# Layer 1's attention on pairs of heads in 64-row halves of the array, in a two-layer transformer kernel

## The chip, the cores and the metric

The kernel runs on the 8 cores of one Trainium2 chip. All cores run the same program on their own data, without exchange. The metric is the device time in microseconds of the slowest core, and a kernel's time is the median of its runs.

## The reference

Input x is 4 sequences of 512 tokens with 128 channels. Two layers follow one another, each of the form x = x + attention(norm(x)) * silu(experts(norm(x))). Layer 0 has 16 heads of 8 channels, a global token and a block mask, and 8 gated experts of which 2 are used. Layer 1 is what the change touches:

```python
# layer 1, attention: 16 heads of 64 channels
qkv = (x @ w_qkv.T).reshape(b, t, dh, 3, h).transpose(3, 0, 4, 1, 2)
q, k, v = qkv[0], qkv[1], qkv[2]
scores = einsum('bhid,bhjd->bhij', q, k) * dh ** -0.5
rel = arange(t)[None, :] - arange(t)[:, None] + (t - 1)
scores = scores + rel_bias[rel].transpose(2, 0, 1)[None]
out = einsum('bhij,bhjd->bhid', softmax(scores), v)
attention = out.transpose(0, 2, 1, 3).reshape(b, t, h * dh) @ w_out.T
# layer 1, experts: 15 routed ones, 3 used, and a shared one
probs = softmax(xt @ router_W + router_b)          # the top 3 weights make cw
routed = sum over e of cw[:, e] * (relu(xt @ eW1[e] + eb1[e]) @ eW2[e] + eb2[e])
x = x + attention * silu(shared + routed)
```

## The kernel before, in words

Two cores share a sequence. Each computes layer 0 for all 512 tokens, and layer 1 for its own 256 query tokens against all 512 keys. The tokens are arranged so that a core's own 256 come first. Every product that needs fp32 precision is split into fp16 parts: a high part (ScalarE copies the fp32 result from PSUM to fp16) and a low part (VectorE or GpSimd subtracts the high part from the fp32 value); `three_passes` (L113 to L116) multiplies high by high, low by high and high by low into one PSUM region. PSUM is one tensor `bank` of 8 banks of 512 fp32 columns.

Each engine has a program written out by hand in the order in which it issues (the blocks in `layer1`), and waits on counting semaphores; nothing is reordered. The work around the change is all of layer 1's loop. It has 18 slots n, one per head and two to drain, and in a slot several heads are at different steps.

- `tensor_project` (L113 to L116 on `late_h`, `late_l`): queries and keys of one head, 128 output rows (64 for q, 64 for k) by 512 tokens.
- `scalar_high` (L1048, L1050) writes the high parts to rows 0 to 63 of `q1` and rows 64 to 127 of `k1`; `vector_split` copies each to the other half (L1057, L1061) and subtracts to get the low parts (L1058, L1062). So one 128-row product computes high times high and low times high together, and a second one (`k2`, `q2`) the rest.
- `tensor_scores` (L1071, bias L1073) gives scores [own queries x 512 keys] for the maximum, `vector_maximum` (L1081) reduces one block of 128 queries over 512 keys, `tensor_row` (L1093) turns the two columns of maxima into a negative row, and `vector_row` (L1099) puts it into row 0 of `q2`, against a row of ones in `k2`.
- `tensor_transposed` (L1111, L1112, bias L1115): scores transposed, keys on the partitions, less the maximum, two of four key chunks per call.
- `scalar_exp` (L1124, twice per head, 128x512) and `scalar_high_p` (L1132, 128x1024) on ScalarE, `gpsimd_low` (L1139) on GpSimd.
- `tensor_weighted` (L1162, L1164, L1166): 24 products of 65 or 64 columns with the values; the 65th column sums the weights. `vector_normalise` (L1172, L1174) divides.
- Experts: one of the 16 per slot, two slots behind: `scalar_split` (L1203), `gpsimd_split` (L1207), `tensor_up` (L113 to L116 on `e_wh`, `e_wl`), `scalar_relu` (L1223), `tensor_down` (L1236, fp32), `vector_accumulate` (L1248).
- Values: `tensor_values`, eight products of 512 columns (4 token blocks by 2 halves of the heads), `scalar_values` (L1494), `vector_values` (L1428). Four stand ahead of the loop, and two each in slots 0 and 1.
- Router: logits ahead of the loop, `vector_top` (L247 to L257) in slot 0, its transpose on TensorE (L263) and its bias product (L273) in slot 2.
- Every second slot two finished heads are transposed (`tensor_turn`, L1345), split (L1530, L1433), and later multiplied with the output weights (`tensor_out`, L1356 to L1358). Then `update` (L729 to L743) closes the layer.

In the profile L449 and L514 are layer 0's score products on 32 of 128 rows (two heads beside each other), L470 and L474 its maxima, L527 its exp, L123 a filler product that keeps TensorE busy.

## Time and profile before

| | us |
|---|---|
| median of 3 runs (lowest, highest) | 229.75 (228.22, 248.36) |
| the profiled execution | 230.69 |
| its span on the slowest core (core 4) | 228.9 |
| spans of the other cores | 221.5 to 227.4 |
| TensorE busy | 194.4 (85%) |
| VectorE busy | 173.4 (76%) |
| ScalarE busy | 132.1 (58%) |
| GpSimd busy | 95.6 (42%) |

The profile is of one execution on the slowest core. Times in its rows are microseconds from the span's start. PE is TensorE (PEld its weight loads, which overlap), DVE VectorE, ACT ScalarE, POOL GpSimd. A matmul's reported end is modelled and includes its way through the array, so the pace of matmuls is read from start to start. Layer 1 runs from about 127 us to the end, its loop from about 140.

### The profile page before, as it was taken

The numbers are of one execution on the slowest core, as the hardware profiler recorded it, in microseconds if no ns is written. First come the engines' busy times: TensorE is split into PE (matmuls) and PEld (weight loads), VectorE is DVE, ScalarE is ACT, GpSimd is POOL, SyncE is SP. The second block draws the span as 40 slices with busy tenths as digits, with TensorE's granted clock in tenths as the row PEclk, the third lists the DMA queues.
The fourth block names the chain that finished last, engine by engine and source line by source line (L and its number), as shares of the span: only waits on it lengthen the run. The fifth ranks groups of instructions, "written<-read, shape, count | busy, mean of one in ns | idle before, by whom it ended". The sixth has DMA issues, their size and how long they took to land. (4 is left out here: it accounts for less than half of the span.)

```text
span 228.9 us, 4531 instructions; the slowest of 8 cores (221.5 to 228.9 us)
## 1 busy us (share of the span) xinstructions
PE 194.4 (85%) x1663; PEld 115.2 (50%) x1663; DVE 173.4 (76%) x411; ACT 132.1 (58%) x241; POOL 95.6 (42%) x114
## 2 busy tenths in 40 slices
PE   7399985979796797869878787939999999999991
PEld 2125111334452554545266433526777877887891
DVE  0825797658878878956786659997799999999464
ACT  4033333466765776666652045935778887887930
POOL 7650210153726454562540360430466456546720
PEclk9855555578999999988999999985999999999999
DMA  6958971001120301000000460000000000000000
GB/s 117 314 170 213 232 153 48 19 27 51 45 69 23 74 22 46 25 24 17 10 0 0 109 261 0 1 3 0 0 4 3 0 3 0 3 0 4 4 0 23
DMA packets 11589, 12.11 MB, mean 53 GB/s; under 512 B 616, under 2 KB 9624, under 8 KB 11440
## 3 DMA queue, kind: packets, MB, share of 16 engines
q1 hardware_dynamic: 11424, 11.55, 19.2%
q10 hardware_dynamic: 144, 0.28, 0.4%
q8 instruction: 13, 0.21, 0.4%
q14 instruction: 8, 0.07, 0.1%
HBM read 11.66 MB, written 0.17 MB: 52 GB/s over the span
## 5 line engine op out<-in xcount | busy, mean ns | idle before, releaser
L1139 POOL TENSOR_TENSOR a_pl<-a_p,a_ph 128x1024 f16<-128x1024 f32 (+1 forms) x16 | 33.1, 2069 | 33.4 <-ACT a_ph L1132 33.4
L669 POOL TENSOR_TENSOR e_hid<-e_th,e_up 128x512 f32<-128x512 f32 x15 | 19.6, 1304 | 20.2 <-issue 13.7
L1124 ACT ACTIVATE a_p<-bank 128x512 f32<-128x512 f32 x32 | 19.1, 598 | 14.7 <-PE bank L1112 13.9
L527 ACT ACTIVATE a_pt<-bank 128x1024 f32<-128x1024 f32 (+2 forms) x24 | 21.1, 880 | 10.2 <-PE bank L514 10.2
L1696 POOL TENSOR_TENSOR late_l<-w_late,late_h 128x256 f16<-128x256 f32 x16 | 11.4, 713 | 25.9 <-ACT late_h L1687 25.8
L1081 DVE TENSOR_REDUCE a_mx<-bank 128x1 f16<-128x512 f32 x32 | 20.5, 685 | 0.1
L474 DVE TENSOR_REDUCE a_top<-bank 128x2 f16<-128x384 f32 (+2 forms) x24 | 19.0, 823 | 1.6 <-PE bank L449 1.6
L644 ACT ACTIVATE e_up<-bank,e_upb 128x512 f32<-128x512 f32 x16 | 11.0, 687 | 12.1 <-PE bank L116 12.1
L1111 PE MATMUL bank<-a_q,a_k 128*128 128x256 f16 x64 | 17.1, 282 | 0.0
L1112 PE MATMUL bank<-a_q,a_k 128*128 128x256 f16 x64 | 17.1, 282 | 0.0
L1132 ACT ACTIVATE a_ph<-a_p 128x1024 f16<-128x1024 f32 x16 | 16.9, 1054 | 0.4
L609 POOL TENSOR_TENSOR w_gul<-w_gu,w_guh 128x512 f16<-128x512 f32 x8 | 9.2, 1156 | 17.9 <-ACT w_guh L605 17.9
L635 DVE TENSOR_SCALAR e_gate<-bank,more 128x512 f32<-128x512 f32 x16 | 11.9, 744 | 5.8 <-PE bank L116 5.7
L696 PEld LDWEIGHTS bank<-w_down,e_hid 128*128 128x128 f32 x128 | 15.5, 192 | 1.0
L696 PE MATMUL bank<-w_down,e_hid 128*128 128x128 f32 x128 | 15.6, 275 | 0.0
L113 PE MATMUL bank<-xh,w_guh 128*128 128x512 f16 x32 | 14.2, 443 | 0.8 <-DVE e_gate L635 0.8
L1071 PE MATMUL bank<-a_k,a_q 128*128 128x512 f16 x32 | 10.9, 395 | 4.4 <-DVE a_k L1062 4.4
L114 PE MATMUL bank<-xh,w_gul 128*128 128x512 f16 x32 | 14.2, 443 | 0.0
L449 PE MATMUL bank<-k,q 32*128 32x192 f16 (+3 forms) x64 | 11.0, 386 | 3.7 <-DVE a_tile L470 2.5
L116 PE MATMUL bank<-xl,w_guh 128*128 128x512 f16 x32 | 14.1, 442 | 0.0
L123 PE MATMUL bank<-idle 128*128 128x512 f16 x40 | 12.2, 459 | 2.2 <-POOL idle L977 1.3
L1162 PE MATMUL bank<-v_parts,a_pl 128*128 128x65 f16 x128 | 13.4, 193 | 0.1
(207 smaller groups left out, 551.5 us busy)
## 6 DMA issues: line engine op xcount, KB each, us to landing
han<-rb_scratch SPq DMA_DIRECT2D x3, 1024.0 KB, 10.9
w_gu<-in_gu SPq DMA_DIRECT2D x8, 256.0 KB, 5.3
w_late<-in_late SPq DMA_DIRECT2D x16, 128.0 KB, 2.1
w_e<-in_e SPq DMA_DIRECT2D x4, 512.0 KB, 8.2
w_down<-in_down SPq DMA_DIRECT2D x1, 1024.0 KB, 10.8
more<-in_more SPq DMA_DIRECT2D x1, 553.0 KB, 7.2
first<-in_first ACTq DMA_DIRECT2D x1, 269.5 KB, 3.7
x<-in_x SPq DMA_DIRECT2D x1, 256.0 KB, 4.9
```

The costliest lines, as they stand in the source:

```text
L113: nc.tensor.matmul(out, wh, xh, start=not begun, stop=False)
L114: nc.tensor.matmul(out, wl, xh, start=False, stop=False)
L474: ins = nc.vector.reduce_max(top[:, g % 2, i, 64 * pair:64 * pair + 64:32], smax[:, :, at:at + SEEN[i]], AXX)
L527: nc.scalar.activation(pt[:, c % 3, 2 * pair:2 * pair + 2, 0:w], st[:, :, 0:w], ACT.Exp, scale=scale).then_inc(s["exp_done"], 1)
L669: nc.gpsimd.tensor_tensor(hid[:, u % 4, :], th[:, u % 3, :], up[:, u % 3, :], ALU.mult).then_inc(s["hid_done"], 1)
L696: ins = nc.tensor.matmul(out[:, i * C:(i + 1) * C], hid[:, (2 * e + half) % 4, i * P:(i + 1) * P], w["down"][:, e, half, :], start=half == ...
L1081: nc.vector.reduce_max(mx[:, h % 2, i:i + 1], smax[:, i, :], AXX).then_inc(s["max_taken"], 1)
L1111: nc.tensor.matmul(ob, k2[:, h % 3, keys], q2[:, h % 3, :], start=True, stop=False)
L1112: ins = nc.tensor.matmul(ob, k1[:, h % 3, keys], q1[:, h % 3, :], start=False, stop=old < 0)
L1124: nc.scalar.activation(p32[:, h % 2, 2 * u:2 * u + 2, :], st[:, u, :].rearrange("p (c n) -> p c n", c=2), ACT.Exp).then_inc(s["exp_done"], 1)
L1132: nc.scalar.activation(ph[:, h % 2], p32[:, h % 2], ACT.Copy).then_inc(s["hi_ready"], 1)
L1139: nc.gpsimd.tensor_tensor(pl[:, h % 2, some], p32[:, h % 2, some], ph[:, h % 2, some], ALU.subtract).then_inc(s["lo_ready"], 1)
```

## The change

The unit is now a pair of heads p (8 of them), and the loop has 17 ticks t = 2p + u. Keys of two heads are made by one projection of 128 rows by 512 tokens, queries of two heads by one of 128 rows by the core's own 256 tokens. A head's 64 channels lie in rows 0 to 63 or 64 to 127, and the score products read only those rows, so the two heads of a pair stand beside each other in the array. No copies between the halves are made. A tick takes half of the keys (transposed scores) or half of the queries (maxima) for both heads: one reduce_max over 128x2x512, one exp over 128x1024. The row of negative maxima comes in through a product of its own with a matrix `row0` that has ones in rows 0 and 64, built by GpSimd in layer 0. The matrix of maxima has 128 columns (mostly zero), so the row product uses the whole array. Low parts of queries and keys are arrays of their own. Experts go in pairs, all eight value products stand ahead of the loop, and the router's transpose and bias product are in tick 0. The weight layout in DRAM follows, with the same sizes.

The diff, cut:

```diff
+            nc.gpsimd.memset(k["row0"][:], 0.0).then_inc(g["row0_ready"], 1)
+            pool.wait_ge(g["row0_ready"], 1)
+            for j in range(2):
+                nc.gpsimd.memset(k["row0"][j * D1:j * D1 + 1], 1.0).then_inc(g["row0_ready"], 1)
...
+    def vector_keys(dve, p):
+        dve.wait_ge(s["k_high"], p + 1)
+        nc.vector.tensor_tensor(kl[:, p % 3, :], keys, kh[:, p % 3, :], ALU.subtract
+                                ).then_inc(s["k_done"], 1)
...
-    def tensor_scores(pe, h, i):
+    def tensor_maxima(pe, t):
...
+        for j in range(2):
+            nc.tensor.matmul(smax[:, j, :], qh[head_rows(j), p % 3, i * P:(i + 1) * P],
+                             kh[head_rows(j), p % 3, :], start=True, stop=False)
+        for j in range(2):
+            ins = nc.tensor.matmul(smax[:, j, OLD:OLD + (i + 1) * P], k["anti16"],
+                                   han[:, 2, 2 * p + j, (1 - i) * P:2 * P], start=False, stop=True)
...
+    def vector_maxima(dve, t):
+        p, i = divmod(t, 2)
+        dve.wait_ge(s["smax_ready"], t + 1)
...
+        nc.vector.reduce_max(mx[:, p % 2, i, 0:P:D1], smax[:], AXX).then_inc(s["max_taken"], 1)
+
+    def tensor_row(pe, p):
+
+
+        pe.wait_ge(s["max_taken"], 2 * p + 2)
+        pe.wait_ge(s["k_done"], min(p + 2, H // 2) if p else 1)
...
+    def tensor_transposed(pe, t):
...
+        if t >= 1:
+            pe.wait_ge(s["exp_done"], t)
+        for j in range(2):
+            nc.tensor.matmul(st[:, j, :].rearrange("p (c n) -> p c n", c=2), k["row0"][head_rows(j), :],
+                             negs[head_rows(j), p % 2, :].unsqueeze(1).to_broadcast([D1, 2, OWN]),
+                             start=True, stop=False)
+        for c in range(2):
+            at = (2 * u + c) * P
+            for a, b in ((kh, qh), (kh, ql), (kl, qh)):
+                for j in range(2):
+                    ins = nc.tensor.matmul(st[:, j, c * OWN:(c + 1) * OWN],
+                                           a[head_rows(j), p % 3, at:at + P],
+                                           b[head_rows(j), p % 3, :], start=False,
+                                           stop=u == 0 and c == 1 and a is kl)
+        if u == 1:
+            for c in range(2):
+                for part in range(2):
+                    for j in range(2):
+                        ins = nc.tensor.matmul(st[:, j, c * OWN + c * P:(c + 1) * OWN],
...
+    def scalar_exp(act, t):
+        act.wait_ge(s["st_ready"], t + 1)
...
+        nc.scalar.activation(p32[:, t % 2], st[:], ACT.Exp).then_inc(s["exp_done"], 1)
```

TensorE's and ScalarE's new loops:

```diff
+            pe.wait_ge(g["v_done"], VU)
+            for t in range(TICKS + 1):
+                p, u = divmod(t, 2)
+                if t + 2 < TICKS:
+                    att["tensor_maxima"](pe, t + 2)
+                if t < TICKS:
+                    att["tensor_transposed"](pe, t)
+                if u == 0 and p + 2 < NK:
+                    if turn_at(t - 1) is not None:
+                        pe.wait_ge(g["zl_ready"], turn_at(t - 1) + 1)
+                    att["tensor_keys"](pe, p + 2)
+                if u == 1:
+                    if p + 1 < NK:
+                        att["tensor_row"](pe, p + 1)
+                    if p + 2 < NK:
...
+                        att["tensor_queries"](pe, p + 2)
+                    moe["tensor_up"](pe, p)
+                    if turn_at(t) is not None:
+                        tensor_turn(pe, turn_at(t))
+                if t == 0:
                     route["tensor_turn"](pe)
...
                     route["tensor_bias"](pe)
+                if u == 0 and p >= 1:
+                    moe["tensor_down"](pe, p - 1)
+                if t == TICKS - 1:
+                    tensor_out(pe, 0, NK // 2)
+                if t == TICKS:
+                    tensor_out(pe, NK // 2, NK - 1)
+                if t >= 1:
+                    att["tensor_weighted"](pe, t - 1)
+            tensor_turn(pe, NK - 1)
+            tensor_out(pe, NK - 1, NK)
...
+            for t in range(TICKS + 1):
+                p, u = divmod(t, 2)
+                if t < TICKS:
+                    att["scalar_exp"](act, t)
+                    att["scalar_high_p"](act, t)
+                if u == 0 and p + 2 < NK:
+                    att["scalar_keys"](act, p + 2)
```

VectorE in the loop, the instructions of one head before (keys and queries of the head after next as L1057 to L1062, maxima of the next head as L1081, the row as L1099, normalise as L1172 and L1174, an expert as L1248):

```order
L1081 TENSOR_REDUCE a_mx<-bank 128x1 [waits a1_row_ready,a1_smax_ready]
L1081 TENSOR_REDUCE a_mx<-bank 128x1 [waits a1_smax_ready]
L1248 SCALAR_TENSOR_TENSOR acc<-bank,cw,acc 128x128 [waits g1_cw_ready,g1_acc_ready,e1_down_done]
L1248 SCALAR_TENSOR_TENSOR acc<-bank,cw,acc 128x128
L1057 COPY a_q<-a_q 64x256 [waits a1_q_high]
L1058 SCALAR_TENSOR_TENSOR a_q<-bank,a_q 64x256
L1061 COPY a_k<-a_k 64x512 [waits a1_k_high]
L1062 TENSOR_TENSOR a_k<-bank,a_k 64x512
L1099 CAST a_q<-bank 1x256 [waits a1_row_ready]
L1172 RECIPROCAL a_r<-bank 128x2 [waits a1_pv_done]
```

The maxima of a head stand first, ahead of everything that waits for ScalarE. The new order, both ticks of pair 2 (maxima L1102, keys' low part L1071, experts L1280, normalise L1201 and L1203, row L1118, queries' low part L1076, output split L1467):

```order
L1102 TENSOR_REDUCE a_mx<-bank 128x2 [waits a1_row_ready,a1_smax_ready]
L1071 TENSOR_TENSOR a_kl<-bank,a_kh 128x512 [waits a1_k_high]
L1280 SCALAR_TENSOR_TENSOR acc<-bank,cw,acc 128x128 [waits e1_accumulated,e1_down_done]
L1280 SCALAR_TENSOR_TENSOR acc<-bank,cw,acc 128x128
L1280 SCALAR_TENSOR_TENSOR acc<-bank,cw,acc 128x128 [waits l1_chain]
L1280 SCALAR_TENSOR_TENSOR acc<-bank,cw,acc 128x128
L1201 RECIPROCAL a_r<-bank 128x4 [waits a1_pv_done]
L1203 TENSOR_TENSOR z<-bank,a_r 128x2x2x64 [waits a1_r_ready]
L1102 TENSOR_REDUCE a_mx<-bank 128x2 [waits a1_smax_ready]
L1118 CAST a_negs<-bank 128x256 [waits a1_st_ready,a1_row_ready]
L1076 SCALAR_TENSOR_TENSOR a_ql<-bank,a_qh 128x256 [waits a1_q_high]
L1467 TENSOR_TENSOR o_zl<-bank,o_zh 128x256 [waits l1_zh_ready]
```

The second tick's maxima (the second L1102 row) now stand behind the keys' low part, the four accumulations and the normalisation.

TensorE near the loop's start, before, in slot 1 (projection L113 to L116 on `xh,late_h`, transposed scores L1111, L1112 and L1115, values L113 to L116 on `late_h,xh`):

```order
L113 MATMUL bank<-xh,late_h 128x512 [waits a1_qk_split]
L114 MATMUL bank<-xh,late_l 128x512
L116 MATMUL bank<-xl,late_h 128x512
L1111 MATMUL bank<-a_q,a_k 128x256 [waits a1_exp_done]
L1112 MATMUL bank<-a_q,a_k 128x256
L1115 MATMUL bank<-han,moved 128x256 x2
L1111 MATMUL bank<-a_q,a_k 128x256
L1112 MATMUL bank<-a_q,a_k 128x256
L1115 MATMUL bank<-han,moved 128x128 x2
L113 MATMUL bank<-late_h,xh 128x512 [waits l1_v_done]
L114 MATMUL bank<-late_h,xl 128x512
L116 MATMUL bank<-late_l,xh 128x512
```

The value products stand inside the slots, and the router's products come only in slot 2. After, the end of tick 0 (scores L1137, keys of pair 2 as L113 to L116, router L263 and L273) and the start of tick 1 (maxima L1088):

```order
L1137 MATMUL bank<-a_qh,a_kh 128x256 x2
L1137 MATMUL bank<-a_ql,a_kh 128x256 x2
L1137 MATMUL bank<-a_qh,a_kl 128x256 x2
L113 MATMUL bank<-xh,late_h 128x512 [waits a1_row_kept,a1_k_done]
L114 MATMUL bank<-xh,late_l 128x512
L116 MATMUL bank<-xl,late_h 128x512
L263 MATMUL bank<-first,cw 16x128 [waits g1_cw_ready]
L263 MATMUL bank<-first,cw 16x128
L273 MATMUL bank<-rows,g_cts 128x128 [waits g1_cts_ready]
L273 MATMUL bank<-rows,g_cts 128x128
L1088 MATMUL bank<-a_kh,a_qh 128x512 [waits a1_max_taken]
```

No value product is in the loop any more (it opens with a wait for all eight value parts, as the diff shows), and the router's wait for `g1_cw_ready` stands behind the keys of tick 0, ahead of all of tick 1.

## Rows read from the trace of the kernel before

**Rows 1.** busy us (x instructions) of PE, PEld, DVE, ACT, POOL; PEclk; DMA; GB/s

```profile
60.00:80.00 20.00, 16.61 (x148) 9.24 (x148) 16.82 (x35) 13.34 (x22) 10.06 (x10) 1.00 0.20 54
154.00:160.00 6.00, 6.00 (x36) 3.71 (x37) 4.75 (x11) 2.77 (x7) 0.43 (x1) 0.54 0.00 0
180.00:200.00 20.00, 20.00 (x236) 15.76 (x234) 19.48 (x53) 16.89 (x34) 11.92 (x10) 1.00 0.01 2
```

**Rows 2.** timeline of TensorE, one head: start us, duration us, engine, line

```profile
179.20 0.38 PE L1071 MATMUL bank<-a_k,a_q 128*128 128x512 f16 x1
...
180.23 0.38 PE L113 MATMUL bank<-xh,late_h 128*128 128x512 f16 x1
...
180.88 0.27 PE L1111 MATMUL bank<-a_q,a_k 128*128 128x256 f16 x1
...
181.97 0.19 PE L1162 MATMUL bank<-v_parts,a_pl 128*128 128x65 f16 x1
...
182.81 0.27 PE L1093 MATMUL bank<-moved,a_mx 128*1 128x128 f16 x2
183.01 0.71 PE L1236 MATMUL bank<-w_e,e_hid 128*128 128x128 f32 x4
183.56 0.38 PE L1071 MATMUL bank<-a_k,a_q 128*128 128x512 f16 x1
```

**Rows 3.** timeline of TensorE, in brackets idle time before and what ended it

```profile
79.52 0.39 PE L494 MATMUL bank<-q,moved 128*128 128x512 f16 x1 [1.35 <-DVE a_top L485]
...
153.98 0.61 PE L1071 MATMUL bank<-a_k,a_q 128*128 128x512 f16 x1 [2.93 <-DVE a_k L1062]
```

**Rows 4.** timeline of VectorE, start of layer 1's loop

```profile
133.02 0.69 DVE L158 TENSOR_TENSOR xl<-bank,xh 128x512 f16<-128x512 f32 x1 [1.48 <-ACT xh L186]
...
147.41 1.17 DVE L249 TENSOR_TENSOR g_row<-g_e,g_red 128x30 f32<-128x30 f32 x1
...
149.33 0.19 DVE L257 TENSOR_TENSOR cw<-g_row,g_rest 128x30 f32<-128x30 f32 x1
...
151.32 1.89 DVE L1061 COPY a_k<-a_k 64x512 f16<-64x512 f16 x1
```

**Rows 5.** VectorE's groups by form: busy us, mean ns, idle before

```profile
L1062 DVE TENSOR_TENSOR a_k<-bank,a_k 64x512 f16<-64x512 f32 x16 | 11.1, 695 | 0.2
L470 DVE TENSOR_REDUCE a_tile<-bank 128x2 f32<-128x1024 f32 x8 | 9.8, 1221 | 4.9 <-PE bank L449 4.9
L1248 DVE SCALAR_TENSOR_TENSOR acc<-bank,cw,acc 128x128 f32<-128x128 f32 x32 | 9.6, 341 | 0.1
...
L1061 DVE COPY a_k<-a_k 64x512 f16<-64x512 f16 x16 | 6.2, 390 | 0.3
```

**Rows 6.** timeline of GpSimd, starts of layer 0 and layer 1

```profile
7.36 1.65 POOL L167 TENSOR_TENSOR n_rstd<-n_var,n_power 128x4 f32<-128x4 f32 x1 [2.76 <-DVE n_var L148]
...
146.40 2.14 POOL L1139 TENSOR_TENSOR a_pl<-a_p,a_ph 128x1024 f16<-128x1024 f32 x1 [4.48 <-ACT a_ph L1132]
...
150.95 2.12 POOL L1139 TENSOR_TENSOR a_pl<-a_p,a_ph 128x1024 f16<-128x1024 f32 x1 [2.02 <-ACT a_ph L1132]
```

**Rows 7.** timeline of TensorE in layer 0, whole array and 32 rows

```profile
63.69 0.38 PE L116 MATMUL bank<-xl,w_guh 128*128 128x512 f16 x1
64.01 0.36 PE L449 MATMUL bank<-k,q 32*128 32x448 f16 x2
...
64.44 0.39 PE L514 MATMUL bank<-a_qm,k 32*128 32x512 f16 x2
```

**Rows 8.** ScalarE's groups by form, whole span

```profile
L1132 ACT ACTIVATE a_ph<-a_p 128x1024 f16<-128x1024 f32 x16 | 16.9, 1054 | 0.4
L1050 ACT ACTIVATE a_k<-bank 64x512 f16<-64x512 f32 x16 | 9.5, 592 | 0.4
L527 ACT ACTIVATE a_pt<-bank 128x1024 f32<-128x1024 f32 x8 | 8.1, 1017 | 0.7 <-PE bank L514 0.7
```

**Rows 9.** timeline of VectorE, its last operation

```profile
226.18 0.43 DVE L743 TENSOR_TENSOR own<-own,u_gated 128x256 f32<-128x256 f32 x1
```

More of the change, by code:

```diff
@@ new lines, in scalar_keys, with scalar_queries @@
+    def scalar_keys(act, p):
+        act.wait_ge(s["k_made"], p + 1)
+        if p >= 3:
+            act.wait_ge(s["st_ready"], 2 * (p - 2))
+        nc.scalar.activation(kh[:, p % 3, :], keys, ACT.Copy).then_inc(s["k_high"], 1)
+    def scalar_queries(act, p):
+        act.wait_ge(s["q_made"], p + 1)
+        if p >= 3:
+            act.wait_ge(s["st_ready"], 2 * (p - 2))
+        nc.scalar.activation(qh[:, p % 3, :], queries, ACT.Copy, scale=scale
+                             ).then_inc(s["q_high"], 1)
@@ new lines, in scalar_relu, with tensor_down @@
+    def scalar_relu(act, q):
+        act.wait_ge(s["a_ready"], q + 1)
+        if q >= 1:
+            act.wait_ge(s["down_done"], q)
+        for b in range(2):
+            e = 2 * q + b
+            ins = nc.scalar.activation(hid[:, b, :], inner[:, b, :], ACT.Relu,
+                                       bias=w["e1_b"][:, e:e + 1])
+        ins.then_inc(s["hid_done"], 1)
+    def tensor_down(pe, q):
+        pe.wait_ge(s["hid_done"], q + 1)
+        for b in range(2):
+            for t in range(NO):
+                ins = nc.tensor.matmul(out[:, b, t, :], hid[:, b, t * P:(t + 1) * P],
+                                       w["e1"][:, 2 * q + b, 1], start=True, stop=True)
@@ L1245, in vector_accumulate @@
         else:
-            dve.wait_ge(s["accumulated"], e)
-        for t in range(NO):
-            ins = nc.vector.scalar_tensor_tensor(acc[:, t, :], outs[e][:, t, :],
-                                                 cw[:, t, e:e + 1], acc[:, t, :], ALU.mult, ALU.add)
+            dve.wait_ge(s["accumulated"], q)
+        for b in range(2):
+            for t in range(NO):
+                e = 2 * q + b
+                ins = nc.vector.scalar_tensor_tensor(acc[:, t, :], out[:, b, t, :],
+                                                     cw[:, t, e:e + 1], acc[:, t, :], ALU.mult,
+                                                     ALU.add)
+            if b == 0:
+                link(ins)
         ins.then_inc(s["accumulated"], 1)
@@ L1606, in program @@
         for part, t in (("h", late_h), ("l", late_l)):
[L1607 to L1608 removed]
+            pairs = t.rearrange("p (c b) n -> p c b n", b=2)
+            w["q" + part], w["k" + part] = pairs[:, :, 0, 0:P], pairs[:, :, 0, P:]
+            w["v" + part], w["out" + part] = pairs[:, :, 1, 0:P], pairs[:, :, 1, P:]
         more_at = columns(MORE_COLS)
```

558 lines of the change are left out of this document (237 added, 321 removed).

## The prediction

> **What bounds the kernel now.** I read the table of stretches first, then TensorE's timeline of one head in layer 1, then the rows of layer 0 that use part of the array, then the idle places in layer 1 and who ends them.
>
> In layer 1's loop TensorE shows no idle time at all, at the full granted clock of 1.00, and VectorE is nearly full beside it (19.48 of 20 us) [rows 1]. One head costs TensorE 4.36 us (179.20 to 183.56) [rows 2]; on every second head two transposes of 0.23 come with it. A pair of heads is so 8.95 us. The starts in these rows give the prices: a projection of three times 512 columns runs from 180.23 to 180.88, so 512 columns cost 0.216 us, and 256 and 128 columns half and a quarter of it (0.109, 0.055); the 24 products of 65 or 64 columns cost 0.745 (0.84 from 181.97 to 182.81, less a change of 0.10, below); one expert's second product 0.55 (183.01 to 183.56). TensorE is the bound there, and VectorE follows closely.
>
> At the loop's start it is otherwise. TensorE sits idle 2.93 us before 153.98 [rows 3]. VectorE had been held: its copy of 64x512 took 1.89 us (mean 0.39) and ended at 153.21, just after GpSimd's 128x1024 operation [rows 4, 5, 6]. The clock then averages 0.54 over 154 to 160 [rows 1], so it stood at 0.50 (1.2 GHz in place of 2.4) for some 5.5 us.
>
> **What the change does to TensorE's work.** Per pair: keys 0.65, queries 0.33 (two heads at once); maxima twice 0.22 with bias 0.11 and 0.22; transposed scores twice 0.87 (0.22 for the row of negative maxima, six pairs of 256 columns by 0.109) and their bias 0.66; row 0.11; weighted 1.49; experts 0.65 and 1.10; transposes 0.22. Sum 7.7 us.
>
> This takes two products in different 64-row halves as one in time. The trace has it for 32 rows only: two of 512 columns last 0.39 us where one of 512 lasts 0.38 [rows 7]. Not side by side would be 2.18 us more per pair; I take the nearest row, side by side.
>
> Changing the part of the array in use costs too. L116 starts at 63.69 and the 32-row pair at 64.01, 0.32 later where 0.216 is the pace: 0.10 for the change [rows 7]. A tick of the new loop has four changes (into halves for the maxima, out for their bias, in for the scores, out again), so eight per pair, 0.8 us. The old 128x1 row product has two per head, into its form and back (183.01 less 182.81 is 0.20 where the two products need 0.11, so the way back costs 0.09) [rows 2], and they go. Bounds: 0 and 0.8 us; I take 0.8. The Trainium skill, page TensorEngine Tiling (Array Packing), section Tiling Modes, says that a change of mode, not of tile, drains the engine. By that rule the 64-row halves pay as the 32-row ones do; without it the time would be that of the rival "no drain" below.
>
> TensorE's work is then 8.53 us per pair against 8.95. That alone would be a gain of 0.4 per pair.
>
> **What VectorE gains and where it is late.** Its two copies (the larger 0.39 [rows 5]) and half of its subtractions go, some 20 us in all. But its order is new. In an even tick stand: maxima, keys' low part, four accumulations, normalise; only then come the odd tick's maxima, and TensorE's row product waits for these, in front of all that follows. Take an even tick that starts at 0:
> - TensorE: changes, maxima, bias and scores end at 1.50; keys to 2.25, experts' second product to 3.35, weighted to 4.10.
> - ScalarE: a matmul's result is seen some 0.2 us after its last start plus its columns, so exp of 128x1024 runs 1.70 to 2.72 (1.02), the high part to 3.80 (1.05), keys' high part 3.71 to 4.30 (0.59) [rows 8].
> - VectorE: keys' low part 4.33 to 5.02 (0.69), accumulations 4.94 to 6.17 (two by two 0.60, with a link between), normalise to about 6.70, odd maxima 6.62 to 7.84 (1.22 for 128x1024) [rows 5].
> - TensorE: the odd tick's own work reaches the row product at 4.10+2.37 = 6.47, but it may start at 7.90. It stands idle 1.43 us. After it: row 0.11, queries 0.33, experts 0.65, transposes 0.22, weighted 0.75 = 2.06. Next pair at 9.96. (An operation that waits for nothing starts some 0.08 us before the reported end of the one ahead of it, as the two accumulations of 0.34 in 0.60 show; a wait for another engine adds 0.03 to 0.06.)
>
> So a pair costs 9.96 us, 1.0 more than before. No other engine is full then: ScalarE has some 6.8 us and GpSimd 4.9. This holds for pairs 1 to 5. Pair 0 has the router in place of the accumulations. Pair 6 has no keys or queries any more: 8.53-0.98+0.2 = 7.75.
>
> **The start of layer 1.** All eight value products now come before the loop, and the loop waits for all eight low parts. VectorE's list from its input's low part (L158, end 133.71) [rows 4] to there: two key parts 1.38, eight value parts 5.2, two maxima 2.4, two query parts 0.8, a row 0.4, three router operations 0.55, together 10.8 us (128x512 from PSUM by L1062's row, 128x256 by some 0.4, the maxima by L470's, all less the overlap) [rows 5], and waits for ScalarE and TensorE of 1.1 (first keys), 0.2 (second maxima), 0.4 (row), 0.6 (second keys). That is 146.85; TensorE has issued its last value product at 144.2 and waits 2.65.
>
> In tick 0 TensorE then does maxima, scores and keys of pair 2 to 149.1 and stands before the router's transpose. VectorE reaches the router's sums only after the keys' low part: scores at 148.35, exp 148.55, high part to 150.66, keys' high part 151.15, low part 151.87. Its L249 waited for GpSimd before (1.17 us, to 148.58, with GpSimd's end at 148.54) [rows 4, 6]; GpSimd's first low part now runs 150.73 to 152.86, so L249 ends at 152.9, and what stands behind it takes 0.94 (to 149.52, as the row of L257 ends). The transpose starts at 153.9: 4.8 us idle. The Trainium skill, page SBUF — State Buffer, section SBUF: two separate sides, says that the port pair of VectorE and GpSimd is an exclusive lock, also for a VectorE operation with two SBUF inputs against a GpSimd read. The rows agree with it for L249; without a lock the transpose would start some 0.6 us earlier.
>
> After the idle time I let the clock read 0.50 for 5.5 us, as behind the idle time before 153.98 [rows 1, 3]. Turn, bias and ScalarE's copy end at 155.6; the odd tick (4.2 us of work) gets 1.9 us done by 159.4 and ends at 161.7.
>
> **The end.** Pair 7 and what follows: even tick 2.9; odd tick with half of the output products 4.65; wait for ScalarE's relu 0.65; 1.10; output 1.0; weighted 0.75; wait for VectorE's accumulations, gate and normalise 1.2; last turn, its two copies and products 1.7; two closing operations 1.2: 15.2 us. The output DMA starts behind the last operation, which before ended at 226.6 of 228.9 [rows 9]. POOL's new presets in layer 0 (some 0.6 us) lie in its 2.76 us of idle time before L167 [rows 6].
>
> **Sum.** 161.7 + 5 x 9.96 + 7.75 + 15.2 = 234.45; the output DMA and what follows add 2.3 as before, so the span is 236.7 against 228.9: 7.8 us more. The profiled execution took 230.69, 0.9 above the median of the runs. On the median: 229.75 + 7.8 = 237.5 us.
>
> **Rivals.**
> - *TensorE alone sets the pace.* If the odd maxima are in time (VectorE finds shorter ways than these rows), pairs cost 8.53: 237.5 - 5 x 1.43 - 0.2 = 230.2. For it: VectorE's sum is only 6.1 us per pair. Against it: the order, which makes a chain of that sum with ScalarE's.
> - *VectorE keeps ahead everywhere, so the change is faster.* Place: the waits for value parts, for the router and for the odd maxima. It decides when the odd maxima end before 6.47 after the pair's start and the router's weights are there when tick 0's keys are issued. Then layer 1 is TensorE's work: the loop starts near 144.4, pair 0 takes 9.3, five pairs 42.7, and 7.5, 15.2 and 2.3 follow: span 221.4, time 222. For it: the two copies that GpSimd held up go, and with them the 2.93 us and the low clock. Against it: keys' low part still stands before the router on VectorE.
> - *No drain between halves and whole.* The chain is 0.3 shorter per pair and the other pairs 0.5 to 1: 234.4.
> - *Halves take turns.* TensorE needs 2.18 more per pair, of which the chain hides half: 1.08 x 5, and some 6 in the other pairs: 249. Against it stand rows 7.
> - *The clock falls once more*, after the idle 2.65 before the loop: 5.5 us at half cost 2.75: 240.3. Idle times of 1.4 in each pair should not do it: layer 0 has one of 1.35 before 79.52, and the clock stays at 1.00 [rows 1, 3].
>
> **Chances.** Forecast 0.50, TensorE alone 0.17, faster everywhere 0.07, no drain 0.10, clock once more 0.10, halves in turn 0.06. Range 230 to 243: it leaves out the faster and the turn-taking case and some of the rest. About 2% can be told from no change, that is below 225.2 or above 234.3: faster 0.07, same 0.24 (230.2, half of the no-drain case and a little of the forecast), slower 0.69.
>
> **What would show it.** Right: in the loop an idle time of some 1.4 us before the row products ended by VectorE's maxima, pairs 10 us apart; 2 to 3 us idle before the loop and 4 to 5 before L263's matmul, with the clock at 0.50 behind it; two 64-row products of 512 columns in 0.4 us; 0.1 between halves and whole. Wrong: pairs 8.5 apart, or a loop that starts before 145.

## The result, and the profile after

| | before | after |
|---|---|---|
| median of 4 runs each, side by side (lowest, highest) | 230.43 us (228.22, 248.36) | 239.9 us (238.01, 252.39) |
| ratio, 95% interval | | 1.0429 [1.0321, 1.0537] |
| the profiled execution, its span | 230.69, 228.9 us | 238.01, 236.1 us |
| TensorE, VectorE busy | 194.4, 173.4 us | 188.1, 148.9 us |

The change makes the kernel 9.5 us slower, with 6 us less work on TensorE and 24 less on VectorE. (In some executions of every kernel a few cores had a lower mean clock and took some per cent longer; the ratios, here and below, leave such executions out, the medians do not.)

Rows are of the slowest core of a run's profiled execution where nothing else is said; for the kernel after that is core 4. Its page begins so: the busy time of each engine, and the granted clock in 40 slices of 5.9 us.

```profile
PE 188.1 (80%) x1743; PEld 108.5 (46%) x1743; DVE 148.9 (63%) x323; ACT 122.5 (52%) x201; POOL 92.6 (39%) x107
...
PEclk9755796579999999999999998559999999999998
```

The stretches of [rows 1], now:

```profile
60.00:80.00 20.00, 16.61 (x152) 9.26 (x155) 16.82 (x36) 13.67 (x23) 10.27 (x11) 1.00 0.17 55
154.00:160.00 6.00, 6.00 (x41) 3.59 (x41) 2.08 (x3) 1.61 (x2) 0.00 (x0) 0.54 0.01 3
180.00:200.00 20.00, 17.01 (x234) 12.58 (x233) 11.93 (x25) 12.88 (x20) 9.86 (x7) 1.00 0.01 2
```

Layer 0 is as it was (16.61 and 16.82 us in its stretch). In layer 1's loop TensorE fell from 20.00 to 17.01 of 20 us and VectorE from 19.48 to 11.93: no engine is full any more. Work was removed from both, and waiting came in its place.

The length of layer 1 is the measure in what follows: from the start of the first high part of its input (ScalarE, L186, second time) to the end of the span, per core. It leaves out what layer 0 does to the start, which here was 2.1 us earlier than in the profiled execution of before:

```profile
130.26 0.60 ACT L186 ACTIVATE xh<-bank 128x512 f16<-128x512 f32 x1 [8.70 <-PE bank L181]
```

The same operation stood at 132.39 before. Layer 1 was so 228.9 - 132.4 = 96.5 us long on core 4 and is 236.1 - 130.3 = 105.8: 9.3 more. On the other seven cores before had 95.5; the median over cores is 95.5 before and 105.8 after.

**The loop.** TensorE's timeline, idle time before an operation and what ended it in brackets:

```profile
144.61 0.39 PE L1088 MATMUL bank<-a_kh,a_qh 64*128 64x512 f16 x2 [2.39 <-DVE v_parts L1462]
...
151.75 0.60 PE L263 MATMUL bank<-first,cw 128*16 128x128 f32 x2 [4.00 <-DVE cw L257]
152.81 1.22 PE L273 MATMUL bank<-rows,g_cts 16*128 16x128 f32 x4 [0.46 <-ACT g_cts L268]
...
160.84 0.39 PE L1088 MATMUL bank<-a_kh,a_qh 64*128 64x512 f16 x2
...
178.70 0.28 PE L1110 MATMUL bank<-moved,a_mx 128*128 128x128 f16 x2 [1.50 <-DVE a_mx L1102]
...
180.85 0.39 PE L1088 MATMUL bank<-a_kh,a_qh 64*128 64x512 f16 x2
181.18 0.29 PE L1091 MATMUL bank<-han,moved 128*128 128x128 f16 x2
181.39 0.39 PE L1130 MATMUL bank<-a_negs,row 64*128 64x512 f16 x2
181.62 0.27 PE L1137 MATMUL bank<-a_qh,a_kh 64*128 64x256 f16 x2
...
190.86 0.39 PE L1088 MATMUL bank<-a_kh,a_qh 64*128 64x512 f16 x2
```

Even ticks start at 160.84, 170.85, 180.85, 190.86, 200.86 and 210.87: a pair takes 10.0 us, where two heads took 8.95. Each pair waits 1.5 us at the row product (L1110), ended by VectorE's maxima. Two 64-row products of 512 columns take the time of one: behind those of L1130 the next ones start 0.23 later (181.39 to 181.62), where 512 columns are 0.22. Behind those of L1088 the whole array is used next, and its product starts 0.33 later (181.18), so 0.11 goes to the change.

VectorE in one pair, beside ScalarE's three operations ahead of it:

```profile
182.48 1.02 ACT L1154 ACTIVATE a_p<-bank 128x1024 f32<-128x1024 f32 x1 [0.84 <-PE bank L1137]
183.53 1.06 ACT L1160 ACTIVATE a_ph<-a_p 128x1024 f16<-128x1024 f32 x1
184.50 0.58 ACT L1060 ACTIVATE a_kh<-bank 128x512 f16<-128x512 f32 x1
```

```profile
185.11 0.69 DVE L1071 TENSOR_TENSOR a_kl<-bank,a_kh 128x512 f16<-128x512 f32 x1 [2.38 <-ACT a_kh L1060]
185.72 1.25 DVE L1280 SCALAR_TENSOR_TENSOR acc<-bank,cw,acc 128x128 f32<-128x128 f32 x4
186.88 0.17 DVE L1201 RECIPROCAL a_r<-bank 128x4 f32<-128x4 f32 x1
187.08 0.42 DVE L1203 TENSOR_TENSOR z<-bank,a_r 128x256 f32<-128x256 f32 x1
187.43 1.22 DVE L1102 TENSOR_REDUCE a_mx<-bank 128x2 f16<-128x1024 f32 x1
```

VectorE does nothing for 2.38 us, until ScalarE's high part of the keys is there, and then five entries without a gap; the odd tick's maxima, which TensorE waits for, are the last. From the pair's start at 180.85 they end at 188.65, 7.80 later.

**The loop's start.** TensorE's projection behind the 2.39 us of idle time, and VectorE's and GpSimd's rows at the router:

```profile
146.29 0.61 PE L113 MATMUL bank<-xh,late_h 128*128 128x512 f16 x1
...
159.18 0.42 PE L114 MATMUL bank<-xh,e_wl 128*128 128x256 f16 x1
...
159.58 0.27 PE L113 MATMUL bank<-xh,e_wh 128*128 128x256 f16 x1
```

```profile
149.02 0.69 DVE L1071 TENSOR_TENSOR a_kl<-bank,a_kh 128x512 f16<-128x512 f32 x1 [2.54 <-ACT a_kh L1060]
...
150.04 0.71 DVE L249 TENSOR_TENSOR g_row<-g_e,g_red 128x30 f32<-128x30 f32 x1
```

```profile
148.58 2.12 POOL L1167 TENSOR_TENSOR a_pl<-a_p,a_ph 128x1024 f16<-128x1024 f32 x1 [7.51 <-ACT a_ph L1160]
```

A product of 512 columns that takes 0.38 at full clock takes 0.61 from 146.29 on, and the granted clock is 0.50 for 146 to 150 and for 150 to 155. It was back at 159.5. VectorE's L249 ends at 150.75, just behind GpSimd's operation (150.70), as in [rows 4, 6].

Not every core did this. Behind the same idle time of 2.39 us the clock stayed at 1.00 on cores 2, 3 and 6 of this execution until shortly before the router's product. Core 2, whose L186 stands at 127.62:

```profile
143.49 0.39 PE L113 MATMUL bank<-xh,late_h 128*128 128x512 f16 x1
...
148.95 0.59 PE L263 MATMUL bank<-first,cw 128*16 128x128 f32 x2 [4.64 <-DVE cw L257]
...
157.43 0.39 PE L1088 MATMUL bank<-a_kh,a_qh 64*128 64x512 f16 x2 [0.69 <-issue]
```

Its pair 1 starts 29.8 us behind L186, core 4's 30.6, and layer 1 took 105.2 us on these three cores, 105.8 to 106.4 on the other five. So the earlier fall cost 0.8 us up to pair 1. Of the 64 cores of the eight kernels here that keep this idle time (after, n2, n3, n4, n7, n8, n9 and n11), the clock fell behind it on 60.

### The profile page after: what moved, and what is told of

Its sections match the earlier page's. It is cut to its first block and busy times, and to the rows that moved or that the text cites. A ratio compares the mean times of both kernels' runs of the same rounds, so it can differ in the third digit from the quotient of the medians.

```text
span 236.1 us, 4483 instructions; the slowest of 8 cores (231.7 to 236.1 us)
## 1 busy us (share of the span) xinstructions
PE 188.1 (80%) x1743; PEld 108.5 (46%) x1743; DVE 148.9 (63%) x323; ACT 122.5 (52%) x201; POOL 92.6 (39%) x107
## 5 line engine op out<-in xcount | busy, mean ns | idle before, releaser
L1154 ACT ACTIVATE a_p<-bank 128x1024 f32<-128x1024 f32 x16 | 16.4, 1024 | 27.8 <-PE bank L1145 20.2
L1102 DVE TENSOR_REDUCE a_mx<-bank 128x2 f16<-128x1024 f32 x16 | 19.6, 1225 | 3.8 <-PE bank L1091 3.8
L1071 DVE TENSOR_TENSOR a_kl<-bank,a_kh 128x512 f16<-128x512 f32 x8 | 5.5, 691 | 16.2 <-ACT a_kh L1060 16.2
L449 PE MATMUL bank<-k,q 32*128 32x192 f16 (+3 forms) x64 | 10.0, 353 | 5.5 <-DVE a_tile L470 2.3
L113 PE MATMUL bank<-xh,w_guh 128*128 128x512 f16 x32 | 13.6, 426 | 0.8 <-DVE e_gate L635 0.8
L114 PE MATMUL bank<-xh,w_gul 128*128 128x512 f16 x32 | 13.7, 427 | 0.0
L116 PE MATMUL bank<-xl,w_guh 128*128 128x512 f16 x32 | 13.7, 427 | 0.0
L1193 PE MATMUL bank<-v_parts,a_ph 128*128 128x64 f16 x128 | 13.4, 195 | 0.0
L1195 PE MATMUL bank<-v_parts,a_ph 128*128 128x65 f16 x128 | 13.4, 192 | 0.0
```

The costliest lines, as they stand in the source:

```text
L113: nc.tensor.matmul(out, wh, xh, start=not begun, stop=False)
L114: nc.tensor.matmul(out, wl, xh, start=False, stop=False)
L116: return nc.tensor.matmul(out, wh, xl, start=False, stop=True)
L1102: nc.vector.reduce_max(mx[:, p % 2, i, 0:P:D1], smax[:], AXX).then_inc(s["max_taken"], 1)
L1154: nc.scalar.activation(p32[:, t % 2], st[:], ACT.Exp).then_inc(s["exp_done"], 1)
```

## The experiments

The theory: in the loop the order of VectorE's even tick makes a chain from TensorE's scores over ScalarE to the odd maxima, which costs 1.5 us a pair; at the loop's start two waits, for the values' low parts and for the router's weights, cost the rest, partly through the clock. Rivals: the array's halves do not really run side by side or cost more at each change; or the gap at L1110 would be filled by another wait once it is gone. All kernels are the one after with the edit shown; "period" is the distance of even ticks in pairs 1 to 5.

**The normalisation of the pair ahead behind the odd maxima (n1_norm).**

```diff
+                if u == 1 and p >= 1:
+                    att["vector_normalise"](dve, p - 1)
                 if u == 0 and p + 2 < NK:
                     att["vector_keys"](dve, p + 2)
...
-                    att["vector_normalise"](dve, p - 1)
+                        att["vector_normalise"](dve, p - 1)
```

> The kernel after, with one move on VectorE: the normalisation of a pair stands behind the odd tick's maxima in place of ahead of them. Theory ORDER (VectorE's queue makes the odd maxima, and so TensorE's row product, late): the chain of an even tick gets shorter by recip and multiply, some 0.55 us; the idle time before the row products falls from 1.49 to 0.9 to 1.0, pairs stand 9.45 apart in place of 10.0, and the time falls by 2.5 to 3 us. Rival HALVES (what is lost is lost on TensorE, in the changes between halves and whole array): pairs stay 10.0 apart and the time stays within 0.5 us.

243.38 us over all four executions, 236.60 and 237.23 in the two that the ratio of 1.0374 [1.0228, 1.0520] uses. Layer 1 took 103.0 to 103.2 us on the four cores that had kept their clock (2.7 less). On one of them, core 3, the period was 9.46 and the wait 0.95:

```profile
163.44 0.28 PE L1110 MATMUL bank<-moved,a_mx 128*128 128x128 f16 x2 [0.95 <-DVE a_mx L1102]
```

The normalisation takes 0.55 us ahead of the maxima (186.88 to 187.43 above), and 0.55 went from the wait and from the period.

**The accumulations moved too (n2_both).** With n1_norm's edit, VectorE's even tick is maxima (even), accumulate, keys' low part, maxima (odd), normalise.

```diff
+                if u == 0 and 1 <= p < NK:
+                    moe["vector_accumulate"](dve, p - 1, link)
                 if u == 0 and p + 2 < NK:
                     att["vector_keys"](dve, p + 2)
...
-                if u == 0 and p >= 1:
+                if t == TICKS:
                     moe["vector_accumulate"](dve, p - 1, link)
...
```

> The kernel after, with VectorE's even tick reordered: maxima, accumulations, keys' low part, then the odd maxima, then normalise. Theory ORDER: accumulations 3.6 to 4.8 after the pair's start, keys' low part to 5.4, odd maxima to 6.6, the row product at 6.65 against 6.47 of TensorE's own: idle time 0.2 in place of 1.49, pairs 8.6 to 8.7 apart, time 6 to 8 us less. Rival HALVES: no gain. Rival SCALAR (ScalarE or GpSimd set the pace): pairs get no shorter than about 9.5.

234.19 us, ratio 1.0252 [1.0122, 1.0382], layer 1 100.3 us (5.6 less), period 8.88, where 6 to 8 us less and 8.6 to 8.7 were expected. VectorE now accumulates in the time in which it waited for ScalarE, and the wait that the trace marked at L1110 is gone. But a new one of 0.35 stands ahead of the even tick.

```profile
167.12 0.28 PE L1110 MATMUL bank<-moved,a_mx 128*128 128x128 f16 x2
169.68 0.39 PE L1088 MATMUL bank<-a_kh,a_qh 64*128 64x512 f16 x2 [0.35 <-issue]
```

```profile
168.25 1.06 ACT L1160 ACTIVATE a_ph<-a_p 128x1024 f16<-128x1024 f32 x1
169.22 0.37 ACT L1066 ACTIVATE a_qh<-bank 128x256 f16<-128x256 f32 x1
```

The trace names no releaser; the maxima need the queries' high part (L1066), which ended at 169.59, 0.09 ahead of them. n9_both_act below tests this.

**ScalarE's high part of the keys ahead of that of the probabilities (n3_actkeys).**

```diff
                     att["scalar_exp"](act, t)
-                    att["scalar_high_p"](act, t)
                 if u == 0 and p + 2 < NK:
                     att["scalar_keys"](act, p + 2)
+                if t < TICKS:
+                    att["scalar_high_p"](act, t)
```

> The kernel after, with one move on ScalarE: in even ticks the keys' high part stands ahead of the high part of the weights in place of behind it. Theory ORDER: the keys' high part is ready 1.0 us earlier, the whole chain behind it shifts by that, idle time before the row product 0.45 to 0.5, pairs 9.0 apart, time 4.5 to 5.5 us less. If the chain did not run through ScalarE (only VectorE's own sum decides), nothing changes.

Ratio 1.0270 [1.0167, 1.0373], layer 1 101.6 us (4.2 less), period 8.92, wait 0.41:

```profile
169.54 0.28 PE L1110 MATMUL bank<-moved,a_mx 128*128 128x128 f16 x2 [0.41 <-DVE a_mx L1102]
```

The wait fell by 1.09, the high part's 1.06 that was taken out of the chain. So the chain runs through ScalarE as well as VectorE: either end of it may be shortened, and the same wait answers.

**The router's choice on VectorE ahead of the loop (n4_router).**

```diff
+            route["vector_top"](dve, link)
             for t in range(TICKS + 1):
...
-                    route["vector_top"](dve, link)
```

> The kernel after, with the router's top-3 operations on VectorE moved from tick 0 (behind the keys' low part) to a place ahead of the loop. Theory START: the 4.0 us idle before L263's product go, the loop's first pair ends 4 to 5 us earlier, and the time falls by 4 to 5 us (more where the clock then comes back earlier). Rival CLOCK (the idle time is only moved to the next wait): under 2 us.

239.5 us (234.75 to 244.27); the runs do not give a ratio with an interval, so its layer 1 and its rows have to do. Layer 1 was 102.4 us: 3.5 less, short of the 4 to 5 expected. On three cores it took 100.2 to 100.5; there the clock was back some 7 us sooner (149.9 on core 3, 156.3 on core 0, whose layer began 0.7 earlier). The 4.00 us ahead of L263 are gone, the period and its wait of 1.50 are as in after:

```profile
146.52 0.61 PE L113 MATMUL bank<-xh,late_h 128*128 128x512 f16 x1
149.53 1.22 PE L273 MATMUL bank<-rows,g_cts 16*128 16x128 f32 x4 [1.12 <-ACT g_cts L268]
```

The projection at 146.52 is again at half clock; the 2.39 us ahead of the loop stood before it as in after, and the wait for the router's copy (L268) grew from 0.46 to 1.12.

**The wait for the values' low parts split (n13_values).** Six of eight before the first scores, all before the router's transpose.

```diff
-            pe.wait_ge(g["v_done"], VU)
             for t in range(TICKS + 1):
...
+                if t == 0:
+                    pe.wait_ge(g["v_done"], NT + 2)
...
                 if t == 0:
+                    pe.wait_ge(g["v_done"], VU)
                     route["tensor_turn"](pe)
```

> Only the wait for the values' low parts is split: six of eight before the first scores, all eight before the router's transpose. If the 2.4 us of idle time ahead of the loop is what lowered the clock from about 146 on, the first keys in the loop (L113 at 512 columns) keep their pace of 0.22 us, the clock is at half only behind the router's idle time for some 5.5 us, and layer 1 is shorter by that wait (some 2 us, as VectorE's first keys' low part comes earlier) and by 1.3 of clock: layer 1 some 102.5 us long in place of 105.8. Rival: the clock falls at that place for another reason (the thin work of the loop's start), and the low clock lasts as long as before: 103.8 to 104. Second rival: the router's idle time is set by VectorE's whole list, and the wait is merely moved to the router: layer 1 within 0.5 of 105.8.

237.1 us, ratio 1.0343 [1.0287, 1.0399], layer 1 103.75 us (2.1 less).

```profile
144.56 0.39 PE L1130 MATMUL bank<-a_negs,row 64*128 64x512 f16 x2 [0.38 <-DVE v_parts L1464]
145.54 0.39 PE L113 MATMUL bank<-xh,late_h 128*128 128x512 f16 x1
151.10 0.59 PE L263 MATMUL bank<-first,cw 128*16 128x128 f32 x2 [4.73 <-DVE cw L257]
...
160.00 0.39 PE L1088 MATMUL bank<-a_kh,a_qh 64*128 64x512 f16 x2 [0.69 <-issue]
```

The projection at 145.54 keeps its 0.39: without the 2.39 us of idle time the clock does not fall there on any of the eight cores, where with it it fell on 60 of 64, so that idle time was what let it fall. The clock is then at half only behind the 4.73, from 151.1 to some 157.2. But layer 1's length is that of the rival, 103.8, not 102.5: the router came 2.1 us earlier (19.4 behind L186 in place of 21.5), which is all that was gained, and what the better clock gave TensorE in the odd tick stood again as 0.69 ahead of pair 1, as it does on core 2 of after. There, too, the queries' high part (ScalarE's L1066, 159.53 to 159.90) ended just before the maxima's start.

**Scores ordered by head (n7_turns).** The second head's products stand behind all of the first's.

```diff
-        for c in range(2):
-            at = (2 * u + c) * P
-            for a, b in ((kh, qh), (kh, ql), (kl, qh)):
-                for j in range(2):
+        for j in range(2):
+            for c in range(2):
+                at = (2 * u + c) * P
+                for a, b in ((kh, qh), (kh, ql), (kl, qh)):
```

> The kernel after with the scores' products ordered by head (all six of one half, then all six of the other) in place of alternating, so that two halves cannot stand beside each other there. If side by side is real, six times 0.109 = 0.65 us more per tick: on the chain in even ticks, hidden under the idle time in odd ones; pairs 10.6 to 10.7 apart in place of 10.0, idle time 0.8 before the row product, time 4 to 6 us more. If halves never ran side by side, nothing changes.

242.24 us, ratio 1.0612 [1.0564, 1.0659], layer 1 108.8 us: 2.9 more than after, period 10.23 in place of 10.01. The direction holds; 0.22 a pair is a third of the 0.6 to 0.7 expected. TensorE's rows say why:

```profile
173.60 0.27 PE L1137 MATMUL bank<-a_qh,a_kh 64*128 64x256 f16 x1
173.71 0.27 PE L1137 MATMUL bank<-a_ql,a_kh 64*128 64x256 f16 x1
173.82 0.27 PE L1137 MATMUL bank<-a_qh,a_kl 64*128 64x256 f16 x1
173.83 0.37 PE L1137 MATMUL bank<-a_qh,a_kh 64*128 64x256 f16 x2
173.95 0.36 PE L1137 MATMUL bank<-a_ql,a_kh 64*128 64x256 f16 x2
...
174.38 0.27 PE L1137 MATMUL bank<-a_qh,a_kl 64*128 64x256 f16 x1
```

The first half's products start every 0.11 us from 173.60 on. The second half's first starts at 173.83, together with the first half's third (173.82), though it stands six behind in the program, and its last at 174.38. So twelve products take eight places of 0.11 us, neither six nor twelve (the nine in the expectation of n8_both_turns below is a miscount), and a tick grew by two places: 0.23 (173.83 less 173.60).

**The same without the wait at the row product (n8_both_turns: n2_both and the order by head).**

> n2_both with the scores' products ordered by head, where TensorE sets the pace and nothing of them is covered. In n7_turns's trace nine places of 0.11 us held the twelve products, where side by side needs six: head 1 starts three products behind head 0. If that is the price, a tick costs 0.23 to 0.33 more and a pair 0.46 to 0.66: pairs 9.35 to 9.55 apart in place of 8.88, layer 1 3.5 to 4.8 longer than 100.3. If ordering by head costs nothing once nothing waits, pairs stay at 8.9; if the halves took full turns, a pair would cost 1.3 more, 10.2.

236.63 us, ratio 1.0332 [1.0264, 1.0401], layer 1 104.2 us against n2_both's 100.3, even ticks at 171.65, 181.00 and 190.34: a period of 9.35, 0.47 above 8.88. Two ticks of 0.23: the price per tick is the same with nothing to cover it. Against the expectation, TensorE does not set the pace here any more than in n2_both; it still waits for the queries' high part:

```profile
181.00 0.39 PE L1088 MATMUL bank<-a_kh,a_qh 64*128 64x512 f16 x2 [0.47 <-issue]
```

The odd tick's scores stand ahead of that part through exp, so their 0.23 reaches the next pair this way, and the even tick's directly. In n7_turns the even tick's 0.23 lengthened the chain, and the odd tick's was covered by the wait at the row product, 1.26 in place of 1.50; the expectation had the price of a tick at nearly three times that.

**Both orders at once (n9_both_act: n2_both, with keys' and queries' high parts ahead of the probabilities' in every tick).**

```diff
                     att["scalar_exp"](act, t)
-                    att["scalar_high_p"](act, t)
                 if u == 0 and p + 2 < NK:
                     att["scalar_keys"](act, p + 2)
+                if u == 1 and p + 2 < NK:
+                    att["scalar_queries"](act, p + 2)
+                if t < TICKS:
+                    att["scalar_high_p"](act, t)
...
-                    if p + 2 < NK:
-                        att["scalar_queries"](act, p + 2)
```

> n2_both with ScalarE's keys' and queries' high parts ahead of the weights' high part in every tick. In n2_both a pair took 8.87 us: 0.35 us idle before the even tick's maxima, which waited for the queries' high part, and ScalarE did that behind the weights' high part. Theory ORDER: this goes too, pairs 8.5 to 8.6 apart, TensorE's own sum of 8.53; layer 1 (from its first high part to the end of the span) 98 to 98.7 us in place of 100.3. Rival SCALAR: pairs stay at 8.8 or more.

231.79 us, ratio 1.0155 [1.0122, 1.0188], layer 1 98.6 us (1.7 below n2_both). Even ticks at 162.17, 170.64, 179.10, 187.57: a period of 8.47 with no wait that the trace marks. The 0.35 of n2_both was thus the queries' high part. A small wait is hidden under the modelled ends:

```profile
176.16 0.83 PE L1145 MATMUL bank<-han,moved 128*128 128x256 f16 x8
176.95 0.28 PE L1110 MATMUL bank<-moved,a_mx 128*128 128x128 f16 x2
```

The row product starts 0.79 behind the first bias product (L1145), where it takes 0.67 when the maxima are early (177.64 to 178.31 in n8_both_turns), and the maxima end at 176.90, 0.05 ahead of it. So TensorE's own work is 8.35 per pair, and the same comes out of after (10.01 less the 1.66 by which its row product starts late).

**Fewer changes between halves and whole (n11_drain: n9_both_act, with the maxima's bias first).** The bias product stands ahead of the heads' own, which then go out in two or three pieces of columns.

```diff
+        for j in range(2):
+            nc.tensor.matmul(smax[:, j, OLD:OLD + (i + 1) * P], k["anti16"],
+                             han[:, 2, 2 * p + j, (1 - i) * P:2 * P], start=True, stop=False)
+        for a, b in ((0, OLD), (OLD, OLD + (i + 1) * P), (OLD + (i + 1) * P, S)):
+            for j in range(2 if b > a else 0):
+                ins = nc.tensor.matmul(smax[:, j, a:b], qh[head_rows(j), p % 3, i * P:(i + 1) * P],
+                                       kh[head_rows(j), p % 3, a:b], start=False,
+                                       stop=b == S)
...
```

> n9_both_act with the maxima's bias products ahead of the maxima's own (which go in two or three column pieces, same columns), so that a tick has two changes between halves and whole array in place of four. If a change costs 0.10 us as in the rows of layer 0: 0.2 per tick, pairs 8.15 to 8.25 apart in place of 8.55, and 2.5 to 3.2 us less than n9_both_act. If it costs nothing between 64 rows and the whole: within 0.3 us of it.

229.68 us, ratio 1.0046 [1.0014, 1.0078], layer 1 96.9 us (1.6 below n9_both_act), period 8.26: 0.21 less for four changes fewer, where 0.4 was expected at most. Of the 2.5 to 3.2 us expected, the median gave 2.1.

```profile
161.08 0.28 PE L1088 MATMUL bank<-han,moved 128*128 128x128 f16 x2
161.29 0.39 PE L1092 MATMUL bank<-a_kh,a_qh 64*128 64x256 f16 x6
161.52 0.38 PE L1132 MATMUL bank<-a_negs,row 64*128 64x512 f16 x2
```

The halves' maxima now run straight into the scores (0.23 for 512 columns), and one change of 0.10 stands behind the bias. Where the rest went is shown too: VectorE's maxima are late again.

```profile
167.28 0.28 PE L1112 MATMUL bank<-moved,a_mx 128*128 128x128 f16 x2 [0.17 <-DVE a_mx L1104]
```

By starts this row product is 0.33 late (1.00 behind the first bias product in place of 0.67), 0.21 more than in n9_both_act. TensorE's own work is so 7.93, 0.42 less than 8.35: the four changes at 0.10 each, of which half came back as that wait.

**Loop and start together (n10_all: n9_both_act, the router's choice ahead of the loop, the split wait).** The edits are those shown.

> n9_both_act with the router's top-3 operations ahead of the loop, and with the loop's wait for all eight value parts split: six before the first scores, eight before the router's transpose. Theory START: no idle time of 2.4 and 4.0 us, so the clock does not fall either; the first pair ends some 8 us earlier than in the kernel after, layer 1 takes 89 to 92 us against 95.5 in the kernel before, and the kernel is 1.5 to 3% faster than the kernel before. Rival CLOCK: the clock falls all the same at the start, layer 1 93 to 95 us, the same as before.

224.05 us, ratio 0.9803 [0.9762, 0.9845], layer 1 90.2 us. The idle time ahead of L263 is 1.23. On four cores layer 1 took 89.2 us, on the others 91.1 to 92.7; on those the clock's mean over 142 to 160 was 0.81 or 0.91, on the four 1.00. Up to that wait the eight cores are alike, and behind it the clock went either way.

**All of it with fewer changes (n12_all_drain: n10_all and the edit of n11_drain).**

> n10_all with the maxima's bias products first, so two changes of the array's parts in a tick and not four. If both gains add, layer 1 is 1.6 us shorter than n10_all's 90.2, some 88.6, pairs 8.26 apart, and the ratio to the kernel before 0.97 to 0.975. If the start gains nothing and pairs are bound by VectorE's maxima instead, pairs stay at 8.4 to 8.5 and the ratio at 0.98.

222.66 us, ratio 0.9630 [0.9567, 0.9693], layer 1 87.75 to 88.03 us on all eight cores, the clock 1.00 over 142 to 160 on each. Core 1's window, and its wait at the router:

```profile
142.00:160.00 18.00, 15.67 (x197) 10.87 (x195) 13.81 (x34) 11.30 (x20) 7.05 (x5) 1.00 0.01 2
```

```profile
147.12 0.38 PE L263 MATMUL bank<-first,cw 128*16 128x128 f32 x2 [1.23 <-DVE cw L257]
```

This is 7.6 us shorter in layer 1 than the kernel before. Against the four cores of n10_all at full clock the edit gives 1.3 us, against its median 2.3. That the clock held on all eight cores because of the edit is not shown, and it did not hold so in every execution: in three of the six, one or two cores had a mean clock of 0.88 over the span and took 222.3 to 223.7 us, where the other cores of these executions had 0.90 to 0.93 and 215.2 to 219.8. The ratio of 0.963 leaves these three out; over all executions the medians are 222.66 and 229.59, a ratio of 0.970.

| | layer 1, us (median of cores) | period |
|---|---|---|
| before | 95.5 | 8.95 |
| after | 105.8 | 10.01 |
| n1_norm (cores at full clock) | 103.1 | 9.46 |
| n2_both | 100.3 | 8.88 |
| n3_actkeys | 101.6 | 8.92 |
| n9_both_act | 98.6 | 8.47 |
| n11_drain | 96.9 | 8.26 |
| n4_router | 102.4 | 10.0 |
| n13_values | 103.8 | 10.0 |
| n7_turns | 108.8 | 10.23 |
| n8_both_turns | 104.2 | 9.35 |
| n10_all | 90.2 | 8.46 |
| n12_all_drain | 87.9 | 8.26 |

## Why the prediction came out as it did

Forecast 237.5 us, measured 239.9. On the profiled executions, which the sum was made for, layer 1 grew by 9.3 us where 7.8 stood in the sum. Counted from the second L186:

- *The loop's start, up to pair 1.* Predicted 161.7 - 132.4 = 29.3 us, measured 160.84 - 130.26 = 30.6: 1.3 more. This is the step that missed, by two terms. The two waits stood where they were predicted: the loop's first product at 14.4 behind L186 (predicted 14.5, idle 2.39 for 2.65), L263 at 21.5 (predicted 21.5). The first term is the clock. The sum let it fall behind the idle time before L263 and read 0.50 for 5.5 us. On core 4 it fell already behind the first idle time, from about 146 on, and was at half until 159.5, 7.7 us behind L263. A part of this was hidden, since TensorE waited for the router anyway (4.00 in place of 4.8, the work ahead of it having run slower). Cores 2, 3 and 6, where the clock fell late as the sum has it, start pair 1 at 29.8: the early fall cost 0.8 us. The rival "the clock falls once more" named this and priced it at 2.75. The second term stood at nothing: ScalarE's high part of the queries at the end of tick 1. On those three cores TensorE stands idle 0.69 for it ahead of pair 1, and with L263 0.2 earlier than predicted this leaves the other 0.5. n13_values has the same 0.69, and n9_both_act shows for the later pairs that such a wait goes when that part is moved forward.
- *Pairs 1 to 5.* Predicted 9.96, measured 10.01: 0.2 us in all. VectorE's chain ended 7.80 behind the pair's start and the row product began at 7.85 (predicted 7.84 and 7.90). The closeness of the whole is in part luck: TensorE's own work up to the row product was 6.19 and not 6.47, so it waited 1.66 by starts (1.50 by the trace's modelled ends) in place of 1.43, and the work behind the row product was 2.16 in place of 2.06. The chain was right in its members: n1_norm, n2_both and n3_actkeys each took one or two out, and the wait went down by what they take.
- *TensorE's own work of 8.53 per pair.* It is 8.35, 0.18 less: 0.20 and 0.08 less in the even tick and in the odd one up to the row product, 0.10 more behind it. The changes between halves and whole at 0.10 each are in it (0.11 and 0.10 in the rows). The 64-row halves run side by side, as the 32-row pair of [rows 7] does: 0.23 from start to start for two of 512 columns. The Trainium skill, page TensorEngine Tiling (Array Packing), section Tiling Modes, has a change of mode drain the engine; the traces agree, with 0.10 us a change, and n11_drain shows that passing on within one mode costs nothing of the kind (0.23 for 512 columns).
- *The end.* Pair 6, pair 7, the end and the output: predicted 7.75 + 15.2 + 2.3 = 25.25, measured 236.1 - 210.87 = 25.2.
- *What the median adds.* Layer 1's part before was 1.0 us longer on core 4 than on the other seven: the clock was at half for 6.8 us there and for 3.4 on each of the others. The sum rested on that core, and for the median core the growth is 10.3 and not 9.3, 2.5 above the 7.8. The medians of the times grew by 9.5 alone; layer 1 begins at 125.9 to 130.3 us on the eight cores of after and at 126.0 to 132.4 on those of before, and the 0.8 lies within that scatter. Between 237.5 and 239.9 stand also 0.7 us by which the median of before rose with its fourth run.
- *The rivals.* TensorE alone did not come in, because of the order and not because of the work: n9_both_act is that rival, built, but for 0.12. Halves in turn did not either; n7_turns and n8_both_turns show that even in the bad order four of the eight places hold two products. "VectorE ahead everywhere" is close to what n10_all is: the rival's sum for layer 1 is 221.4 - 132.4 = 89.0, and the four cores of n10_all whose clock held took 89.2.

Where the expected saving went is thus known. TensorE's work per pair fell from 8.95 to 8.35 us, VectorE's by far more. The order of VectorE's even tick took 1.66 us a pair and so more than that; the values moved ahead of the loop and the router behind the first keys took 6.4 us of idle time and a clock at half behind it.

## What to carry to other kernels

When work is merged into larger operations, write down for each engine what stands ahead of the one result that another engine waits for, and price that chain with the new sizes; the busy share of an engine that falls is no sign that the result comes earlier. Put the operation that others wait for first, and let those without a near reader (here the normalisation, the accumulations, the probabilities' high part) fill the time in which the engine waits anyway. Removing one wait of a chain uncovers the next at once (1.5 us at the row product became 0.35 ahead of the maxima), so such edits are to be tried together.

## What the runs showed of the hardware beyond what I had expected

- Products in the two 64-row halves overlap even when the program does not alternate them: with six of one half and then six of the other, the second half's first product started with the first half's third, two places behind its first, and a tick cost 0.23 us more than in alternation.
- An idle time of 2.4 us ahead of the loop was followed by the half clock (0.61 for a product that takes 0.38) on 60 of 64 cores. On the other four, three of them in the execution of after, it was not, and without that idle time it was on none of eight. What decides it between cores is open. The idle times of 1.5 us in every pair of 10 us left the clock at 1.00 all through the loop.
- In n10_all the same idle time of 1.23 us was followed by a lower clock on some cores and by none on others, with 1.9 us or more between their layers' lengths.
